# Routing steps moved between units, and one expert stage, the third shared load and the token products moved with them

## The chip, the cores and the metric

The kernel runs on one core of a Trainium2 chip. The metric is device time in microseconds for one execution; lower is better. TensorE is called PE here, VectorE DVE, ScalarE ACT, GpSimd POOL and SyncE SP, as the profile does.

## The reference

One transformer block over x of shape (2, 1024, 512), so 2048 tokens in 16 row tiles of 128, all in float32:

1. mod = silu(c) Wmod gives scales, shifts and gates.
2. h = layernorm(x)(1 + ca) + sa goes through a token shift with a gated projection, a second layernorm, key and value projections, a linear scan over time and an output projection; x gains ga times the result.
3. h = layernorm(x)(1 + cb) + sb goes through a mixture of experts with a shared expert; x gains gb times the result.

The part around the change is step 3:

```python
probs = softmax(x @ Wr); topw, topi = top_k(probs, 4)
shared = silu(x @ Wsg) * (x @ Wsu) @ Wsd * sigmoid(x @ Wse)
pos = running count of each expert over (token, k); valid = pos < 64
xe[expert, pos] += x[tok] * valid
ye = (silu(xe @ Wg) * (xe @ Wu)) @ Wd          # 32 experts, F = 352
out = shared.at[tok].add(ye[sel, pos] * w * valid)
```

The shared expert has 1408 hidden columns, that is 11 chunks of 128.

## The kernel before

**Units.** The shared expert is cut into 4 parts of 2, 3, 3 and 3 chunks of hidden columns, and the tokens into 4 groups of 512. A unit is one part of one group; unit u = 4p + g. Each chunk of a unit has two *halves* (gate and up, `half`, 12 matmuls each of 512 columns, because every operand is split into a high and a low float32r part and three of the four products are made). A unit ends with four *down* products, one per row tile (3 matmuls per chunk). The first chunks of down 0 and down 1 are issued together ahead of the last chunk of down 0. Units 0 to 2 run among the attention steps; from unit 3 on (`EARLY`) they run by themselves, in the loop over `UNITS` that each engine has.

**What the other engines do in a unit.** For each chunk ACT makes silu of gate, DVE multiplies by up (`gate_up`), ACT rounds the product to its high part, and DVE subtracts to get the low part. At the end of a unit DVE makes the low parts of the next group's tokens (`lo_group`, chunks 0 and 1 before `down` 0, chunks 2 and 3 after `down` 2) and adds each down product to the residual, which frees the bank for the down product two later. At the changes of part, DVE also makes the low parts of the next weights (`lo_weights`).

**Routing.** `ROUTE` is unit 4. Around it stand: `top_experts` (best four per token), `experts_ones` (one-hot of experts, DVE), the mask (three additions on POOL, lines 629 to 631, which wait for `ones_ok`), `pairs_before` (a scan on DVE, which waits for the mask), PE's `positions` (two float32 matmuls, waits for `scan_ok`), `counts_picked` and `positions` on DVE (a reduction), `slots` (ten small operations), `pair_ids`, four `slots_of(q)` (a one-hot block 128 x 2048 for each group, in three buffers), PE's eight `slot_tokens(s)` (8 small matmuls each, two per block), `slot_table` (DVE; POOL can then gather the rows of pair 0) and `slot_weights` (five small operations of DVE).

**Expert pairs.** The 32 experts run as 16 pairs. The stages of pair j are gate/up (stage 0, 32 matmuls), the turn of the product (stage 1), and the down product together with the transposes of the rows of pair j + 1 (stage 2). They are spread evenly over `PLACES`: (u, k), with k = 0 to 5 behind each half and k = 6 to 9 behind each down product, of units 6 to 11, from `PAIRS_FROM` on. Every engine has a `pair_stages(u, k)` at these places. From unit 12 (`MERGE`) on the expert rows are gathered and joined.

**SP's queue.** All loads of weights stand in one order in the SP program. For each pair it waits until gate/up of pair j has been done (`eg_full`), issues the four loads of gate/up of pair j + 1, waits for the down product (`ey_full`), issues the down weights, then sends the rows `ye` of pair j and waits until they have landed (`ye_sent`). The weights of part 3 of the shared expert (`load_shared(sp, 3, ...)`, 2.36 MB) are sent in three portions, one in each of the rounds j = 9, 10 and 11, behind the down weights. The load for pair 0 waits for all four blocks, for six of the eight token products and for `slotw_ok`, since `egu` and `ed` share memory with the routing tables.

Of the kernel before, what the change touches and what calls it, by code (L numbers as in the profile page):

```python
# [23 lines left out]
P = 128  # L24
# [34 lines left out]
def build(nc, x, Wk, Wv, Wo, Wts, gate, time_decay, time_first, ln_w, ln_b,  # L59
# [11 lines left out]
    NG = NT // GT  # L71
    NP = E // 2
# [4 lines left out]
    EARLY = NG - 1  # L77
# [9 lines left out]
    wsg_v = Wsg.rearrange("(c p) f -> p c f", p=P)  # L87
    wsu_v = Wsu.rearrange("(c p) f -> p c f", p=P)

    with ExitStack() as ctx:  # L90
# [309 lines left out]
        def splits(p, k):  # L400
            return sum(PARTS[:p]) + p + k
# [10 lines left out]
        ROUTE = EARLY + 1  # L412


        PAIRS_FROM = (6, 6)
        PLACES = [(u, k) for u in range(PAIRS_FROM[0], MERGE) for k in range(2 * PARTS[UNITS[u][0]] + GT)
                  if (u, k) >= PAIRS_FROM]
        STAGES = 3 * NP + 1
# [1 line left out]
        for s in range(STAGES):  # L420
            stages_at.setdefault(PLACES[s * len(PLACES) // STAGES], []).append(divmod(s - 1, 3))

        def load_shared(sp, p, parts=range(3)):
            lo, n = P * sum(PARTS[:p]), PARTS[p]
            for w in parts:
                if w < 2:
                    sp.dma_start(wguN[:, w, :, 0:n * P], (wsg_v, wsu_v)[w][:, :, lo:lo + n * P]).then_inc(w_in, 16)
                else:
                    sp.dma_start(wdN[:, 0:n, :], Wsd[lo:lo + n * P, :].rearrange("(f p) h -> p f h", p=P)).then_inc(w_in, 16)

        with nc.Block() as block:

            @block.sync
            def _(sp):
# [54 lines left out]
                def load_down(j):  # L489
                    for e in range(2):  # L490
                        sp.dma_start(ed[:, e, 0:2, :], Wd[2 * j + e, 0:2 * P, :].rearrange("(c p) h -> p c h", p=P)).then_inc(dn_in, 16)
                        sp.dma_start(ed[0:F - 2 * P, e, 2, :], Wd[2 * j + e, 2 * P:F, :]).then_inc(dn_in, 16)

                for k in range(3):
                    sp.wait_ge(h2_sent[k], 16 * len(range(k, NT, 3)))
                sp.wait_ge(wlo_ok, splits(2, 0))
                load_shared(sp, 2)

                sp.wait_ge(at_ok, NG)
                sp.wait_ge(tok_full, NG - 1)  # L500
                sp.wait_ge(slotw_ok, 1)
                load_gate_up(0)
                sp.wait_ge(tok_full, NG)
                load_down(0)
                sp.sem_inc(ye_free, 1)
                for j in range(NP):
                    if j + 1 < NP:
                        sp.wait_ge(eg_full, j + 1)
                        load_gate_up(j + 1)
                        sp.wait_ge(ey_full, j + 1)  # L510
                        load_down(j + 1)
                    if NP // 2 + 1 <= j < NP // 2 + 4:

                        sp.wait_ge(wlo_ok, splits(3, 0))
                        load_shared(sp, 3, (j - NP // 2 - 1,))
                    sp.wait_ge(ye_ok, j + 1)
                    sp.dma_start(ye_dram[j * P:(j + 1) * P, :], ye[:, :]).then_inc(ye_sent, 16)
                    sp.wait_ge(ye_sent, 16 * (j + 1))
                    sp.sem_inc(ye_free, 1)
# [435 lines left out]
            def _(dve):  # L955
# [273 lines left out]
                def positions():  # L1229
                    link(v.tensor_reduce(pos[:, :, :], picked, AX.X, ALU.add))  # L1230
# [120 lines left out]
                for u, (p, g) in enumerate(UNITS):  # L1351
                    if u < EARLY:
                        continue
                    n, last = PARTS[p], g == NG - 1
                    for f in range(n):
                        pair_stages(u, 2 * f)
                        if u == ROUTE and f == 0:
                            experts_ones()
                        if u == ROUTE + 1 and f == 0:
                            positions()  # L1360
                            slots()
                        if u == ROUTE + 2 and f == 0:
                            slots_of(2)
                        if u == ROUTE + 2 and f == 2:
                            slot_table()
                        gate_up(p, g, f)
                        if u == EARLY and f == 0:
                            top_experts(EARLY)
                        if f == 0 and g == 0 and p:
                            for k in weights_ahead(u - 1)[2:]:  # L1370
                                lo_weights(p, k)
                            lo_weights(p, n)
                        if u == ROUTE and f == 0:
                            pairs_before()
                        if u == ROUTE and f == 1:
                            counts_picked()
                        if u == ROUTE + 1 and f == 0:
                            pair_ids()
                            slots_of(0)
                        if u == ROUTE + 1 and f == 1:  # L1380
                            slots_of(1)
                            slot_weights()
                        if u == ROUTE + 2 and f == 0:
                            slots_of(3)
                        pair_stages(u, 2 * f + 1)
                        for m in joins(u, f):
                            combine(g, m)
                        if last and p + 1 < len(PARTS) and 0 < f < n - 1:
                            lo_weights(p + 1, f - 1)

                    ahead = u + 1 < len(UNITS)
                    if ahead:
                        lo_group(*UNITS[u + 1], chunks=range(0, C // 2))
                    down(p, g, 0)
                    pair_stages(u, 2 * n)
                    down(p, g, 1)
                    pair_stages(u, 2 * n + 1)
                    if weights_ahead(u):
                        lo_weights(p + 1, weights_ahead(u)[0])
                    for m in joins(u, 3):  # L1400
                        combine(g, m)
                    down(p, g, 2)
                    pair_stages(u, 2 * n + 2)
                    if ahead:
                        lo_group(*UNITS[u + 1], chunks=range(C // 2, C))
                    for m in joins(u, 4):
                        combine(g, m)
                    down(p, g, 3)
                    pair_stages(u, 2 * n + 3)
                    if weights_ahead(u):  # L1410
                        lo_weights(p + 1, weights_ahead(u)[1])

            @block.tensor
            def _(pe):
# [297 lines left out]
                for u, (p, g) in enumerate(UNITS):  # L1712
# [3 lines left out]
                    for f in range(n):  # L1716
# [3 lines left out]
                            positions()  # L1720
                        if u == ROUTE + 1 and f == 2:
                            slot_tokens(0)
                        if u == ROUTE + 2 and f == 0:
                            slot_tokens(4)
                        if u == ROUTE + 2 and f == 2:
                            slot_tokens(7)
                        half(p, g, f, 1)
                        pair_stages(u, 2 * f + 1)
                        if u == ROUTE + 1 and f == 2:
                            slot_tokens(1)  # L1730
                        if u == ROUTE + 2 and f < 2:
                            slot_tokens(f + 5)
                    for m in range(GT):
                        down(p, g, m)
                        if u == ROUTE + 1 and m % 2 == 0:
                            slot_tokens(m // 2 + 2)
                        pair_stages(u, 2 * n + m)


# [26 lines left out]
```

## Time and profile before

| | us |
|---|---|
| median of 3 executions | 779.6 (777.24 to 781.01) |
| the profiled execution | 777.24 |
| its span | 775.4 |
| PE busy | 697.3 (90%) |
| DVE busy | 421.2 (54%) |
| ACT busy | 269.1 (35%) |
| POOL busy | 206.1 (27%) |

The time of an execution is the span of the profile and a little more around it. The mean DMA traffic is 144 GB/s over the span; from about 350 to 640 us, where the experts run, most slices of 19.4 us have 260 to 310 GB/s. Busy times of different engines overlap, so they don't add up to the span. A matmul of 512 columns is shown as 0.39 us long, but its successor starts 0.227 us after it; the start times tell the rate. Unit 3 starts at 257 us, unit 4 at 277, unit 5 at 314, unit 6 at 343 and unit 7 at 388.

### The profile page before, as it was taken

The numbers are of one execution on the slowest core, as the hardware profiler recorded it, in microseconds if no ns is written. First come the engines' busy times: TensorE is split into PE (matmuls) and PEld (weight loads), VectorE is DVE, ScalarE is ACT, GpSimd is POOL, SyncE is SP. The second block draws the span as 40 slices with busy tenths as digits, with TensorE's granted clock in tenths as the row PEclk, the third lists the DMA queues.
The fourth block names the chain that finished last, engine by engine and source line by source line (L and its number), as shares of the span: only waits on it lengthen the run. The fifth ranks groups of instructions, "written<-read, shape, count | busy, mean of one in ns | idle before, by whom it ended". The sixth has DMA issues, their size and how long they took to land.

```text
span 775.4 us, 9099 instructions
## 1 busy us (share of the span) xinstructions
PE 697.3 (90%) x3281; PEld 484.1 (62%) x3281; DVE 421.2 (54%) x780; ACT 269.1 (35%) x525; POOL 206.1 (27%) x202
## 2 busy tenths in 40 slices
PE   5888669989888878999899999999998999897995
PEld 3665538767566755878466556655655566785773
DVE  2759756468396695873403423314023135878877
ACT  2444855555645342112124132222231242322320
POOL 0254343534213220000000000000000004788872
PEclk9899986999979998999999999999999999998999
DMA  8650000000131003005588777878888882511111
GB/s 284 235 183 1 0 28 14 28 15 14 42 137 41 28 0 123 0 1 195 188 274 302 275 270 261 291 269 312 294 314 304 279 291 74 147 50 35 42 41 68
DMA packets 48152, 111.45 MB, mean 144 GB/s; under 512 B 9056, under 2 KB 13172, under 8 KB 48108
## 3 DMA queue, kind: packets, MB, share of 16 engines
q1 hardware_dynamic: 41708, 102.46, 37.5%
q0 software_dynamic: 6400, 8.42, 3.8%
q8 instruction: 26, 0.43, 0.2%
q14 instruction: 18, 0.15, 0.1%
HBM read 110.83 MB, written 12.58 MB: 159 GB/s over the span
## 4 chain that ended last, share of the span: by engine, by line
PE 34%; DMA 7%; DVE 5%; issue 4%; POOL 3%; SPq 1%; ACT 1%; POOLq 0%; DVEq 0%
PE bank L1557 13%; PE bank L1612 9%; PE bank L1629 5%; PE bank L1569 5%; DMA expert_rows<-ye 3%; DMA egu<-in_L_ffn_Wu_dram 2%; POOL egu L654 2%; DVE ytmp L1282 1%; DMA xg<-h_rows,slot_tok 1%; PE bank L1600 1%; POOL ed L654 1%; PE bank L1618 1%; DVE prod L1150 1%; DVE prodL L1152 1%; ACT prodH L829 0%
## 5 line engine op out<-in xcount | busy, mean ns | idle before, releaser
L1557 PE MATMUL bank<-xsH,wguH 128*128 128x512 f32 x352 | 145.7, 414 | 7.5 <-DVE xsL L1142 7.3
L1557 PE MATMUL bank<-xsL,wguH 128*128 128x512 f32 x352 | 139.8, 397 | 0.0
L1557 PE MATMUL bank<-xsH,wguL 128*128 128x512 f32 x352 | 139.3, 396 | 0.0
L636 POOL DMA_INDIRECT xg<-h_rows,slot_tok x16 | 15.4, 964 | 311.2 <-PE bank L1600 238.6
L1557 PEld LDWEIGHTS bank<-xsH,wguH 128*128 128x128 f32 x352 | 67.7, 192 | 32.5 <-issue 15.5
L1569 PE MATMUL bank<-wdH,prodH 128*128 128x512 f32 x176 | 76.8, 436 | 10.5 <-DVE prodL L1152 6.1
L1612 PE MATMUL bank<-egu,xeT 128*64 128x352 f32 x512 | 80.4, 467 | 4.3 <-DMA egu<-in_L_ffn_Wu_dram 4.3
L1150 DVE TENSOR_TENSOR prod<-bank,silu 128x512 f32<-128x512 f32 x38 | 26.2, 689 | 100.8 <-PE bank L1557 80.1
L1557 PEld LDWEIGHTS bank<-xsL,wguH 128*128 128x128 f32 x352 | 67.3, 191 | 15.1
L1557 PEld LDWEIGHTS bank<-xsH,wguL 128*128 128x128 f32 x352 | 67.9, 193 | 13.3 <-issue 0.5
L1569 PE MATMUL bank<-wdH,prodL 128*128 128x512 f32 x176 | 71.3, 405 | 0.0
L1569 PE MATMUL bank<-wdL,prodH 128*128 128x512 f32 x176 | 71.3, 405 | 0.0
L829 ACT ACTIVATE prodH<-prod 128x512 fp32r<-128x512 f32 x38 | 24.0, 631 | 135.6 <-DVE prod L1150 135.6
L823 ACT ACTIVATE silu<-bank 128x512 f32<-128x512 f32 x44 | 26.2, 596 | 110.4 <-PE bank L1557 110.2
L1612 PEld LDWEIGHTS bank<-egu,xeT 128*64 128x64 f32 x512 | 35.7, 138 | 45.3 <-issue 39.4
L1275 DVE TENSOR_TENSOR eprod<-bank,esilu 128x352 f32<-128x352 f32 x16 | 8.4, 524 | 89.4 <-ACT esilu L839 89.4
L654 POOL DMA_INDIRECT egu<-expert_rows,y_idx x44 | 49.1, 1116 | 20.5 <-issue 11.9
L1569 PEld LDWEIGHTS bank<-wdH,prodH 128*128 128x128 f32 x176 | 34.4, 195 | 31.0 <-issue 8.3
L1509 PE MATMUL bank<-wtsH,hT 128*128 128x512 f32 x128 | 46.6, 426 | 3.8 <-DVE wtsL L996 3.3
L1142 DVE TENSOR_TENSOR xsL<-h2T,xsH 128x512 fp32r<-128x512 f32 x64 | 42.4, 708 | 12.5 <-ACT xsH L815 12.5
L1171 DVE SCALAR_TENSOR_TENSOR ytmp<-bank,sigma,gate_b 128x512 f32<-128x512 f32 x48 | 35.8, 747 | 20.2 <-PE bank L1569 19.3
L1629 PE MATMUL bank<-ed,epT 128*64 128x512 f32 (+1 forms) x192 | 44.8, 600 | 0.5 <-issue 0.5
(229 smaller groups left out, 1106.7 us busy)
## 6 DMA issues: line engine op xcount, KB each, us to landing
egu<-in_L_ffn_Wg_dram SPq DMA_DIRECT2D x32, 704.0 KB, 5.8
egu<-in_L_ffn_Wu_dram SPq DMA_DIRECT2D x32, 704.0 KB, 7.1
ed<-in_L_ffn_Wd_dram SPq DMA_DIRECT2D x32, 512.0 KB, 6.1
h2T<-in_L_wmod_dram SPq DMA_DIRECT2D x6, 1024.0 KB, 8.2
ed<-in_L_ffn_Wd_dram SPq DMA_DIRECT2D x32, 192.0 KB, 6.7
xres<-in_L_attn_x_dram SPq DMA_DIRECT2D x4, 1024.0 KB, 10.6
h_rows<-ho SPq DMA_DIRECT2D x16, 256.0 KB, 2.0
expert_rows<-ye SPq DMA_DIRECT2D x16, 256.0 KB, 8.3
```

The source lines that it names most:

```text
L636: gp.indirect_dma_start(xg[:, :], None, h2_dram[:, :], bass.IndirectOffsetOnAxis(slot_tok[:, j:j + 1], axis=0)).then_inc(xg_in, 16)
L654: gp.indirect_dma_start(yg[i % NY][:, k, :], None, ye_dram[:, :], bass.IndirectOffsetOnAxis(y_idx[:, i, k:k + 1], axis=0), bounds_check=E ...
L823: a.activation(silu[:, :], gB[:, :], ACT.Silu).then_inc(silu_ok, 1)
L829: a.activation(prodH[f][:, :], src[:, :], ACT.Copy).then_inc(phi_ok, 1)
L1142: v.tensor_tensor(xsL[:, c, :], h2T[:, g, c, :], xsH[:, c, :].bitcast(F32), ALU.subtract).then_inc(xlo_ok, 1)
L1150: v.tensor_tensor(to[:, :], uB[:, :], silu[:, :], ALU.mult).then_inc(prod_ok, 1)
L1171: v.scalar_tensor_tensor(y[:, :], dB[m % 2][:, :], sigma[:, i:i + 1], gate_b[:, i // BT, :], ALU.mult, ALU.mult).then_inc(d_used[m % 2], 1)
L1509: ins = mm.matmul(s_bank[k][:, :], l[:, c, :], r[:, c, :], start=(n == 0), stop=(n == 3 * C - 1))
L1557: ins = mm.matmul(bk[:, :], l[f][:, w, c, :], r[:, c, :], start=(k == 0), stop=(k == 3 * C - 1))
L1569: ins = mm.matmul(dB[m % 2][:, :], l[f][:, m * P:(m + 1) * P], r[f][:, :], start=(f == 0 and k == 0), stop=(f == nf - 1 and k == 2))
L1612: ins = mm.matmul(bk[side, 0:F], xeT[:, c, side], egu[:, e, w, c, :], start=(c == 0), stop=(c == C - 1))
L1629: ins = mm.matmul(eyB[side, :], epT[0:n, c, side], ed[0:n, e, c, :], start=(c == 0), stop=(c == len(FC) - 1))
```

## The change

Six edits, in the order of the diff:

1. `PAIRS_FROM` goes from (6, 6) to (6, 5): the stages are spread over 55 places instead of 54. Of the 49 stages 25 move one place forward, the others stay. The first is behind the last half of unit 6 instead of behind its first down product; the last stays at (11, 8).
2. `load_shared` has no parts any more; the whole of part 3 is loaded at the start of round j = 9, ahead of gate/up of pair 10.
3. The load for pair 0 waits for all eight token products and for `slotw_ok`; the down weights follow it at once.
4. On DVE: `experts_ones` moves from unit 4 (ahead of chunk 0) to unit 3 (behind chunk 1); `pairs_before` from behind to ahead of chunk 0 of unit 4; `positions` from ahead of chunk 0 of unit 5 to behind chunk 2 of unit 4; `slots` to behind chunk 0 of unit 5; `pair_ids` and `slots_of(0)` from behind chunk 0 to behind chunk 1 of unit 5; `slots_of(1)` and `slots_of(2)` to behind chunk 2 of unit 5 (from behind chunk 1 of unit 5 and from ahead of chunk 0 of unit 6); `slot_weights` from behind chunk 1 of unit 5 to behind chunk 1 of unit 6; `slot_table` from ahead of chunk 2 to ahead of chunk 1 of unit 6. `slots_of(3)` stays behind chunk 0 of unit 6.
5. On PE: `slot_tokens` 2 to 5 stand behind the four down products of unit 5 (before: 2 and 3 behind down 0 and 2, 4 and 5 in unit 6).
6. On PE: `slot_tokens(6)` stands behind chunk 0 of unit 6 and `slot_tokens(7)` between the halves of chunk 1 (before: behind chunk 1 and between the halves of chunk 2).

```diff
-        PAIRS_FROM = (6, 6)
+        PAIRS_FROM = (6, 5)
...
-        def load_shared(sp, p, parts=range(3)):
+        def load_shared(sp, p):
...
+                def load_part(p):
+                    sp.wait_ge(wlo_ok, splits(p, 0))
+                    load_shared(sp, p)
...
-                sp.wait_ge(at_ok, NG)
-                sp.wait_ge(tok_full, NG - 1)
+                load_part(2)
+                sp.wait_ge(tok_full, NG)
                 sp.wait_ge(slotw_ok, 1)
                 load_gate_up(0)
-                sp.wait_ge(tok_full, NG)
                 load_down(0)
                 sp.sem_inc(ye_free, 1)
                 for j in range(NP):
+                    if j == NP // 2 + 1:
+                        load_part(3)
                     if j + 1 < NP:
                         sp.wait_ge(eg_full, j + 1)
                         load_gate_up(j + 1)
                         sp.wait_ge(ey_full, j + 1)
                         load_down(j + 1)
-                    if NP // 2 + 1 <= j < NP // 2 + 4:
-
-                        sp.wait_ge(wlo_ok, splits(3, 0))
-                        load_shared(sp, 3, (j - NP // 2 - 1,))
...
                         if u == ROUTE and f == 0:
-                            experts_ones()
-                        if u == ROUTE + 1 and f == 0:
-                            positions()
-                            slots()
-                        if u == ROUTE + 2 and f == 0:
-                            slots_of(2)
-                        if u == ROUTE + 2 and f == 2:
+                            pairs_before()
+                        if u == ROUTE + 2 and f == 1:
                             slot_table()
                         gate_up(p, g, f)
                         if u == EARLY and f == 0:
                             top_experts(EARLY)
+                        if u == EARLY and f == 1:
+                            experts_ones()
...
-                        if u == ROUTE and f == 0:
-                            pairs_before()
                         if u == ROUTE and f == 1:
                             counts_picked()
+                        if u == ROUTE and f == 2:
+                            positions()
                         if u == ROUTE + 1 and f == 0:
+                            slots()
+                        if u == ROUTE + 1 and f == 1:
                             pair_ids()
                             slots_of(0)
-                        if u == ROUTE + 1 and f == 1:
+                        if u == ROUTE + 1 and f == 2:
                             slots_of(1)
-                            slot_weights()
+                            slots_of(2)
                         if u == ROUTE + 2 and f == 0:
                             slots_of(3)
+                        if u == ROUTE + 2 and f == 1:
+                            slot_weights()
...
                         if u == ROUTE + 1 and f == 2:
                             slot_tokens(0)
-                        if u == ROUTE + 2 and f == 0:
-                            slot_tokens(4)
-                        if u == ROUTE + 2 and f == 2:
+                        if u == ROUTE + 2 and f == 1:
                             slot_tokens(7)
                         half(p, g, f, 1)
                         pair_stages(u, 2 * f + 1)
                         if u == ROUTE + 1 and f == 2:
                             slot_tokens(1)
-                        if u == ROUTE + 2 and f < 2:
-                            slot_tokens(f + 5)
+                        if u == ROUTE + 2 and f == 0:
+                            slot_tokens(6)
                     for m in range(GT):
                         down(p, g, m)
-                        if u == ROUTE + 1 and m % 2 == 0:
-                            slot_tokens(m // 2 + 2)
+                        if u == ROUTE + 1:
+                            slot_tokens(m + 2)
                         pair_stages(u, 2 * n + m)
```

## Rows read from the trace of the kernel before

**Rows 1.** timeline of PE, unit 4: start us, us, instructions, [idle before <- releaser]

```profile
293.83 2.04 PE L1651 MATMUL bank<-ed,xeT 128*128 128x512 f32 x2 [7.49 <-DVE ed L1219]
...
297.77 0.39 PE L1557 MATMUL bank<-xsH,wguL 128*128 128x512 f32 x1
```

**Rows 2.** timeline of PE, unit 6

```profile
346.56 1.06 PE L1662 MATMUL bank<-ids,hot 128*128 128x16 f32 x8 [1.05 <-DVE hot L1256]
...
372.06 0.75 PE L1600 MATMUL bank<-ident,xg 128*128 128x128 f32 x4 [2.87 <-DMA xg<-h_rows,slot_tok]
```

**Rows 3.** waits of PE: us in total, times, longest us

```profile
PE bank L1612 <- DMA egu<-in_L_ffn_Wu_dram: 4.3, 3, 2.1
```

**Rows 4.** timeline of DVE, units 3 and 4

```profile
282.45 2.50 DVE L1210 TENSOR_TENSOR egu<-egu,iota_e 128x512 f32<-128x512 f32 x4
...
292.47 1.21 DVE L1219 TENSOR_TENSOR_SCAN ed<-ed 128x512 f32<-128x512 f32 x1
```

**Rows 5.** timeline of POOL, the mask

```profile
285.04 1.31 POOL L629 TENSOR_TENSOR ed<-egu 128x512 f32<-128x512 f32 x1 [26.18 <-DVE egu L1210]
...
288.41 2.38 POOL L631 TENSOR_TENSOR ed<-ed,egu 128x512 f32<-128x512 f32 x1
```

**Rows 6.** chain of waits, PE's pieces in order of time: start us, us, what

```profile
362.12 0.81 PE bank L1662 x8
...
374.01 5.99 PE bank L1612 x32
...
384.67 2.73 PE bank L1629 x12
...
388.08 2.77 PE bank L1557 x12
...
390.84 4.88 PE bank L1612 x32
```

**Rows 7.** stretches: busy us of each engine, then granted clock, DMA share, GB/s

```profile
298.00:299.00 1.00, 1.00 (x6) 0.84 (x5) 0.00 (x0) 0.00 (x0) 0.00 (x0) 1.00 1.08 382
...
349.00:350.00 1.00, 1.00 (x4) 0.81 (x3) 0.00 (x0) 0.00 (x0) 0.00 (x0) 0.50 0.00 0
```

**Rows 8.** timeline of PE, unit 3: a wait for DVE

```profile
273.81 0.51 PE L1569 MATMUL bank<-wdH,prodH 128*128 128x512 f32 x1 [0.21 <-DVE ytmp L1171]
```

**Rows 9.** forms of two DVE lines: shortest/median/longest ns

```profile
L1132 DVE TENSOR_TENSOR wguL<-wguN,wguH x9: 1215/1218/2222, 276.0 to 651.8; 128x1024 fp32r<-128x1024 f32 x9
...
L1136 DVE TENSOR_TENSOR wdL<-wdN,wdH x9: 677/684/2004, 289.3 to 660.1; 128x512 fp32r<-128x512 f32 x9
```

**Rows 10.** timeline of DVE, unit 5

```profile
316.48 2.28 DVE L1230 TENSOR_REDUCE egu<-ed 128x64 f32<-128x2048 f32 x1
...
323.12 1.22 DVE L1246 TENSOR_TENSOR ed<-egu,iota_e 128x1024 f32<-128x1024 f32 x1
...
325.51 2.28 DVE L1256 TENSOR_TENSOR hot<-egu,xeT 128x2048 fp32r<-128x2048 f32 x1
...
331.91 0.21 DVE L1264 TENSOR_REDUCE rmax<-top 128x16 f32<-128x64 f32 x1
...
333.07 0.68 DVE L1150 TENSOR_TENSOR prod<-bank,silu 128x512 f32<-128x512 f32 x1
...
335.07 1.29 DVE L1142 TENSOR_TENSOR xsL<-h2T,xsH 128x512 fp32r<-128x512 f32 x2
```

**Rows 11.** timeline of SP's queue, pair 0 to pair 2

```profile
389.35 0.74 SPq L517 DMA_DIRECT2D expert_rows<-ye  x1
...
397.25 0.34 SPq L487 DMA_DIRECT2D egu<-in_L_ffn_Wg_dram  x1
...
398.58 0.65 SPq L487 DMA_DIRECT2D egu<-in_L_ffn_Wu_dram  x1
```

**Rows 12.** the page, DMA issues: KB each, median us from issue to landing

```profile
egu<-in_L_ffn_Wu_dram SPq DMA_DIRECT2D x32, 704.0 KB, 7.1
...
expert_rows<-ye SPq DMA_DIRECT2D x16, 256.0 KB, 8.3
```

More of the change, by code:

```diff
@@ L421, in build @@
             stages_at.setdefault(PLACES[s * len(PLACES) // STAGES], []).append(divmod(s - 1, 3))
-        def load_shared(sp, p, parts=range(3)):
+        def load_shared(sp, p):
             lo, n = P * sum(PARTS[:p]), PARTS[p]
[L425 to L429, printed above, removed]
+            sp.dma_start(wguN[:, 0, :, 0:n * P], wsg_v[:, :, lo:lo + n * P]).then_inc(w_in, 16)
+            sp.dma_start(wguN[:, 1, :, 0:n * P], wsu_v[:, :, lo:lo + n * P]).then_inc(w_in, 16)
+            sp.dma_start(wdN[:, 0:n, :], Wsd[lo:lo + n * P, :].rearrange("(f p) h -> p f h", p=P)).then_inc(w_in, 16)
         with nc.Block() as block:
@@ L492, in load_down @@
                         sp.dma_start(ed[0:F - 2 * P, e, 2, :], Wd[2 * j + e, 2 * P:F, :]).then_inc(dn_in, 16)
+                def load_part(p):
+                    sp.wait_ge(wlo_ok, splits(p, 0))
+                    load_shared(sp, p)
                 for k in range(3):
                     sp.wait_ge(h2_sent[k], 16 * len(range(k, NT, 3)))
-                sp.wait_ge(wlo_ok, splits(2, 0))
-                load_shared(sp, 2)
-                sp.wait_ge(at_ok, NG)
-                sp.wait_ge(tok_full, NG - 1)
+                load_part(2)
+                sp.wait_ge(tok_full, NG)
                 sp.wait_ge(slotw_ok, 1)
                 load_gate_up(0)
-                sp.wait_ge(tok_full, NG)
                 load_down(0)
```

## The prediction

> **What bounds the kernel now.** I read the page first: PE is busy 90% of the span, so its idle time and the stretches in which it runs at the low clock are what a change of order can move. The waits of PE by cause came next, then PE, DVE and POOL in order of time around the routing (units 3 to 6), then SP's queue. The reader is to see three gaps of PE. In unit 4 it stands 7.49 us until the counting scan on DVE is done, and its first matmul at full speed is only at 297.77 [rows 1]. In unit 6 it stands 1.05 us for the third one-hot block and 2.87 us for the first gathered rows [rows 2]. After that PE is nearly always full up to unit 12; what is left is 4.3 us in three waits for expert weights [rows 3]. The position matmuls cannot start before a chain that passes through POOL: ones on DVE (282.45), mask on POOL (285.04 to 290.79), scan on DVE (292.47) [rows 4, 5].
>
> **What goes.** The ones move from unit 4 to unit 3, the mask follows them, and the scan stands before unit 4's first product. Gate/up products come every 5.5 us (two halves of 2.77 us, [rows 6]), so the scan is ready by the time PE asks: the 7.49 us go. So do the 1.05 us, since the third block is now built in unit 5. The first gather is asked for one chunk (5.5 us) earlier against rows that PE wants one down piece (3.4 us, 15 matmuls at 0.23) earlier, and between the last token batch and the rows lie three halves, 8.3 us, where now there are one half and 15 matmuls, 6.2 us; 2.1 us of the 2.87 are covered by that alone, and no weight load is in flight beside it any more, so I take the rest as gone. Sum of gaps removed: 11.4 us.
> Each of the three is followed by the low clock. After the first the two position matmuls and one ordinary one take 3.94 us (293.83 to 297.77), half of which, 1.9, is the clock. After the second the granted clock is 0.50 [rows 7], that is 1.2 instead of 2.4 GHz, for about 3.3 us: 1.6 us. After the third 32 expert matmuls take 5.99 us instead of 4.88 and what precedes them (372.06 to 374.01) 0.6 more than usual [rows 2, 6]: 1.7 us. With these 5.2 us, 16.6 us go.
>
> **What comes, in order of the units.** The question for each moved DVE piece is when PE wants what stands behind it.
> (a) Ones in unit 3 (2.5 us and a cast of 0.2, [rows 4]). Behind them on DVE are the xsL subtractions for unit 4 and the down products that give PE its banks back. PE already waits there for DVE (0.21 us at 273.81, the first of two such rows, [rows 8]), so there is no slack: +2.7 us. Then the POOL mask runs beside this tight DVE chain. Now it runs beside the weight remainders: a subtraction of 1024 columns takes 2.22 us instead of 1.22, one of 512 takes 2.00 instead of 0.68 [rows 9], together 2.3 us. In unit 3 these 2.3 us fall on PE: 5.0 us in all; bounds 2.7 (POOL disturbs nothing) and 8.4 (POOL's whole 5.7 us, [rows 5], in series).
> The Trainium skill, page "SBUF — State Buffer" (section "Who interferes with whom"), says that a DVE instruction with two SBUF inputs and a GpSimd instruction that reads SBUF exclude each other for the whole instruction. It speaks against moving the mask beside a chain that PE waits for. The two stretched rows agree with it in kind. By it alone (a) would come nearer to 8.4 than to 2.7, and the sum could reach some 3 us more; the sum keeps the 5.0 of the rows.
> (b) The reduction of the positions (2.28 us, [rows 10]) moves from unit 5 to the end of unit 4, ahead of unit 5's subtractions and the down products. PE waits 0.17 us for DVE there today (310.12, the second row of the kind in [rows 8]): +2.3 us.
> (c) Unit 5, first token batch. It needs the pair ids (2.39 us) and the first one-hot block (2.28 us), which now come after the second product instead of the first. From the end of that chunk's second half: product, ScalarE's rounding and remainder 2.1 us (333.07 to 335.07 and the pick-up), 2.4, 2.3, so 6.8 us [rows 10]. PE arrives after one half, 2.77 us: +4.1 us, where it is covered now.
> (d) End of unit 5. DVE builds two blocks (4.5 us) between the third product (2.1) and the subtractions (1.3) and first down product (0.8): the bank that PE's third down piece needs is free 8.6 us after the last half. PE gets there after three batches of 0.81 and 18 matmuls (4.1 us), 6.6 us: +2.1 us. Four batches instead of two stand in unit 5's downs, two instead of four in unit 6; that costs nothing.
> (e) Unit 6: batch 6 stands right behind the first chunk's second half, but the fourth block is built after that chunk's product: 2.1 + 2.3, and nothing of PE lies between: +4.4 us.
> (f) The first expert load. SP starts it at slotw_ok, and the slot weights (1.25 us, 331.91 to 333.07, [rows 10]) now come after the second product of unit 6. Measured from that chunk's end: 2.1 + 1.25 + 0.1, and 8.4 us until all four transfers are in (the last is issued 1.3 us after the first, 397.25 and 398.58, [rows 11], and lands 7.1 us later, [rows 12]), is 11.9. PE wants the weights after two halves (5.5), the row transposes (0.7) and 15 matmuls (3.4), 9.6 us: +2.3 us.
> Gaps added: 5.0 + 2.3 + 4.1 + 2.1 + 4.4 + 2.3 = 20.2 us. Clock: gaps of 1.05 and 2.87 us were each followed by a fall worth 1.6 or 1.7, while the longest wait for weights, 2.1 us [rows 3], was followed by no slow expert matmuls. I take five falls of 1.5, 7.5 us; bounds three (4.5) and six of 1.8 (10.8). Balance up to the first pair: 27.7 - 16.6 = +11.1 us.
>
> **The expert stretch (units 7 to 11).** The 49 stages are spread over 55 places instead of 54; the last, the down product of pair 15, stays at (11, 8), so starting earlier shortens nothing by itself (PE's work is the same and only its waits count). But gate/up of pairs 4, 7, 10 and 13 now stands three down places behind that of the pair before. From one to the next PE has 21 matmuls (4.8), a turn (0.5), a down product (2.73) and transposes (0.7): 8.7 us, where the shortest now is 10.84 (380.00 to 390.84, [rows 6]). The load of the next gate/up waits for the landing of ye: down product ends, ye issued 1.95 us later (384.67 + 2.73, then 389.35, [rows 6, 11]), landed after 8.3 [rows 12], so 10.2 us, which is 1.2 us after the end of gate/up (0.7 + 3.4 + 4.9 = 9.0). Plus 8.4 to land, 9.6: PE waits 0.9 us, at three of the four (the fourth is below): +2.7; bounds 0 and 4.8.
> The whole third load of the shared expert (2.36 MB) now goes into SP's queue ahead of gate/up of pair 10, which is one of the four. At 382 GB/s [rows 7] that is 6.2 us; the wait there is 1.2 + 6.2 + 8.4 - 8.7 = 7.1 us, and 1.5 for the clock after it. Down weights and ye of the next pair land about 4.5 us after the gate/up weights, before PE is through these (4.9), so it is paid once. What goes is the 4.3 us that the three portions cost today. Balance: 2.7 + 7.1 + 1.5 - 4.3 = +7.0 us; bounds +1 (most of the load in spare queue time) and +10.
> From unit 12 on both kernels do the same work, counted from the last pair: nothing.
>
> **Sum.** +11.1 + 7.0 = +18.1 us. The profiled execution took 777.2 us (span 775.4, 1.8 around it) and is the fastest of three; the sum gives 795.3 for it and 797.7 against the median 779.6.
>
> **Rivals.**
> 1. The added DVE waits are covered and only the gaps go (faster). Its place is units 4 to 6, its price -16.6 + 7.0: 770 us. It decides if the one-hot blocks are ready within one half (2.77 us) of the chunk that precedes them; a block and a product are 4.4 [rows 10]. For it: DVE is busy only 54%. Against: each wait is order, not load.
> 2. The lump load costs no more than its portions, and the short intervals none: +11.1 alone, 790.7. For it: DMA is idle for part of each pair's period. Against: the order in SP's queue.
> 3. The clock hardly falls after the added gaps: 7.5 + 1.5 less, 788.7. For it: the 2.1 us wait without a fall. Against: all three routing gaps had one.
> 4. POOL blocks DVE wholly in unit 3, and every short interval costs its bound: +3.4 and +2.1, with 3 us more of clock, 806.
> 5. The earlier start does nothing and all else cancels: about 780. It needs (c) and (e) not to exist.
>
> **How the numbers follow.** Forecast 0.56, rival 2 0.13, rival 3 0.12, rival 4 0.10, rival 1 0.04, rival 5 0.02; 0.03 for a mixture below +4 us. Half a per cent (3.9 us) is about what a measurement of this kernel can tell from no change. Slower 0.92, same 0.03, faster 0.05. The forecast's own range is 790 to 804; with rivals 2, 3 and 4 the range is 786 to 806.
>
> **What would show it.** Right: no wait of PE before the positions; waits of PE for the one-hot blocks near 4 us in unit 5 and again in unit 6, each followed by a granted clock of 0.5; longer waits for DVE in the down pieces of units 3 to 5; one wait of 6 to 8 us for expert weights at pair 10. Wrong: token batches that start without a wait, or a sum of PE's waits for expert weights under 4 us. If the first expert gate/up product starts less than 5 us later than now (373.9, [rows 2]: right behind the gathered rows and three matmuls), the routing part is wrong.

## The result and the profile after

| | before | changed |
|---|---|---|
| median, us | 780.31 (4 runs) | 810.36 (4 runs, 808.41 to 815.47) |
| ratio, 95% interval | | 1.038 (1.0339 to 1.0421) |
| span of the profiled execution | 775.4 | 806.3 |
| PE busy | 697.3 | 708.9 |

The changed kernel is 30 us slower; the forecast was 18 us slower (797.7, range 786 to 806). The direction and most places are right, the size is not, and the measured time is outside the range. The medians are over all executions, while the ratios leave out those that ran over 1.5% above the fastest of their kernel.

The waits of PE in the changed kernel, those that differ (us in total, times, longest):

```profile
PE bank L1609 <- DMA egu<-in_L_ffn_Wu_dram: 18.2, 6, 8.9
...
PE bank L1659 <- DVE hot L1252: 8.6, 2, 4.4
PE bank L1566 <- DVE ytmp L1167: 8.6, 4, 3.9
```

The position wait of [rows 1] is not in the list any more; the wait for weights of [rows 3] has gone from 4.3 to 18.2 us. In order of time, PE's larger gaps from unit 3 on:

```profile
280.21 0.80 PE L1566 MATMUL bank<-wdH,prodH 128*128 128x512 f32 x1 [3.91 <-DVE ytmp L1167]
...
293.54 1.88 PE L1648 MATMUL bank<-ed,xeT 128*128 128x512 f32 x2
...
311.84 0.50 PE L1566 MATMUL bank<-wdH,prodH 128*128 128x512 f32 x1 [2.45 <-DVE ytmp L1167]
...
334.03 1.50 PE L1659 MATMUL bank<-ids,hot 128*128 128x16 f32 x8 [4.22 <-DVE hot L1252]
...
349.35 0.50 PE L1566 MATMUL bank<-wdH,prodH 128*128 128x512 f32 x1 [1.42 <-DVE ytmp L1167]
...
365.48 1.87 PE L1659 MATMUL bank<-ids,hot 128*128 128x16 f32 x8 [4.43 <-DVE hot L1252]
...
389.68 6.33 PE L1609 MATMUL bank<-egu,xeT 128*64 128x352 f32 x32 [4.23 <-DMA egu<-in_L_ffn_Wu_dram]
...
459.63 6.65 PE L1609 MATMUL bank<-egu,xeT 128*64 128x352 f32 x32 [2.44 <-DMA egu<-in_L_ffn_Wu_dram]
...
514.64 4.95 PE L1609 MATMUL bank<-egu,xeT 128*64 128x352 f32 x32 [1.52 <-DMA egu<-in_L_ffn_Wu_dram]
...
575.28 7.39 PE L1609 MATMUL bank<-egu,xeT 128*64 128x352 f32 x32 [8.86 <-DMA egu<-in_L_ffn_Wu_dram]
...
630.46 4.95 PE L1609 MATMUL bank<-egu,xeT 128*64 128x352 f32 x32 [0.99 <-DMA egu<-in_L_ffn_Wu_dram]
```

The reader is to see two families: waits for DVE's routing pieces up to 366 us, and waits for the gate/up weights of pairs 0, 4, 7, 10 and 13 (and one of 0.16 us at pair 1, 405.42). The position matmuls (293.54) have no wait ahead of them. The 32 matmuls of a pair take 4.95 us at full clock, and 6.3 to 7.4 where the clock fell around the gap.

Where the 30.9 us of span lie, from the start times of unit 3, of the first gate/up product of the pairs (pair 0) and of the last (pair 15). PE idle is the stretch less PE's busy time. "Clock" is PE's busy time times (1 - granted clock), summed over stretches of 1 us:

| stretch | before | changed | difference | PE idle | clock |
|---|---|---|---|---|---|
| start to unit 3 | 256.95 | 259.70 | +2.75 | -0.9 | +4.1 |
| unit 3 to pair 0 | 116.99 | 129.98 | +13.0 | 13.3 to 22.0 | 5.8 to 9.6 |
| pair 0 to pair 15 | 262.71 | 278.37 | +15.7 | 5.3 to 15.1 | 1.1 to 5.6 |
| pair 15 to end | 138.75 | 138.25 | -0.5 | | |

The first stretch has the same instructions in all kernels here. In the fourteen profiles of this case it ends between 256.95 and 261.5 us, and the profile of before is the earliest of them; so I don't count the 2.75 us as the change's. The third stretch holds 0.7 us more work, since pair 0 now stands one down piece earlier. The two stretches that the change touches, and the last, make +28.2 us.

### The profile page after: what moved, and what is told of

Same layout as the page of the kernel before. It is cut to its first block, busy times and chain, and to the rows that moved or that the text cites. A ratio compares the mean times of both kernels' runs of the same rounds, so it can differ in the third digit from the quotient of the medians.

```text
span 806.3 us, 9100 instructions
## 1 busy us (share of the span) xinstructions
PE 708.9 (88%) x3281; PEld 491.3 (61%) x3281; DVE 421.5 (52%) x780; ACT 268.8 (33%) x525; POOL 205.8 (26%) x202
## 4 chain that ended last, share of the span: by engine, by line
PE 31%; DMA 11%; DVE 5%; issue 5%; POOL 3%; SPq 2%; ACT 1%; POOLq 0%; DVEq 0%
PE bank L1554 15%; PE bank L1609 9%; DMA egu<-in_L_ffn_Wu_dram 7%; PE bank L1626 4%; DMA expert_rows<-ye 3%; PE bank L1566 3%; POOL egu L650 2%; DVE ytmp L1278 1%; SPq L485 1%; DVE prod L1146 1%; DVE prodL L1148 1%; POOL ed L650 1%; ACT prodH L825 1%; DVE hot L1252 1%; PE bank L1597 1%
## 5 line engine op out<-in xcount | busy, mean ns | idle before, releaser
L1609 PE MATMUL bank<-egu,xeT 128*64 128x352 f32 x512 | 84.8, 487 | 18.2 <-DMA egu<-in_L_ffn_Wu_dram 18.2
L1554 PEld LDWEIGHTS bank<-xsL,wguH 128*128 128x128 f32 x352 | 68.1, 194 | 15.1
```

The source lines that it names most:

```text
L1554: ins = mm.matmul(bk[:, :], l[f][:, w, c, :], r[:, c, :], start=(k == 0), stop=(k == 3 * C - 1))
L1609: ins = mm.matmul(bk[side, 0:F], xeT[:, c, side], egu[:, e, w, c, :], start=(c == 0), stop=(c == C - 1))
```

## The experiments

Theory A throughout is that of the prediction: each moved piece costs PE the wait from where it stands until its data are ready, and the low clock after it. The rivals differ by experiment; theories A1 and A3 of experiments 11 and 12 are guesses at why a load lands late. Each expectation is quoted.

The changed kernel was timed with the first measurement only; the experiments ran later, beside the kernel before (medians 779.66 to 781.31). "Faster than the changed kernel" below is a difference from its median of 810.36. Over all its 29 executions on record the median is 809.53, the range 804.93 to 816.28. So here are three measures side by side, in us against the changed kernel; the third is the profiled execution from the start of unit 3 to the end, which leaves out the first stretch:

| experiment | by medians | by the ratios to before | profile from unit 3 |
|---|---|---|---|
| 2, portions again | -4.7 | -3.2 | -3.2 |
| 3, pairs from (6, 6) | -11.9 | -8.9 | -10.8 |
| 4, routing of units 5 and 6 as before | -16.3 | -13.4 | -13.7 |
| 5, batch 6 later | -6.8 | -4.5 | -6.8 |
| 6, ids and first block earlier | -5.6 | -5.6 | -3.1 |
| 11, down weights held | +3.7 | +6.2 | +2.4 |
| 12, first gather only | -1.9 | -1.4 | -0.2 |

Only for 3 and 4 does the interval of the ratio lie clear of that of the changed kernel (1.0339 to 1.0421). For the others the argument rests on PE's waits in the profiles, not on the times.

**1. The whole third load, alone.** The kernel before with this edit:

```diff
                 for j in range(NP):
+                    if j == NP // 2 + 1:
+                        sp.wait_ge(wlo_ok, splits(3, 0))
+                        load_shared(sp, 3)
...
-                    if NP // 2 + 1 <= j < NP // 2 + 4:
-                        sp.wait_ge(wlo_ok, splits(3, 0))
-                        load_shared(sp, 3, (j - NP // 2 - 1,))
```

> The kernel before with one edit: the third shared part (2.36 MB) stands whole ahead of gate/up of pair 10 in SP's queue instead of in three portions behind the down weights of three rounds. Theory A (the place in SP's queue costs): the pair interval here is the long one (11.5 us from the end of one gate/up to the next, 8.7 in the changed kernel), where in the changed kernel the weights landed 18 us after it; PE waits once, 6 to 7.5 us, the low clock after it costs about 2 us, and the 4.3 us of the portions go: +4 to +5 us, about 784.5. Theory B (the load costs the same bytes wherever it stands): no change, within 1 us of before.

Measured: 785.37 against 781.31, +4.1 us by the medians; by the ratio, 1.0077 (1.0042 to 1.0112), 3.3 to 8.7 us. Its waits of PE for expert weights, where before had three of 4.3 us in all:

```profile
PE bank L1611 <- DMA egu<-in_L_ffn_Wu_dram: 7.5, 2, 6.6
```

The wait of 6.6 us is at pair 10, and the clock fell behind it (its 32 matmuls take 6.81 us). Theory A holds: the load's place in the queue is a cost of its own.

**2. The changed kernel with three portions again** (edit 1 reversed in the changed kernel).

```diff
-                    if j == NP // 2 + 1:
-                        load_part(3)
...
+                    if NP // 2 + 1 <= j < NP // 2 + 4:
...
+                        load_shared(sp, 3, (j - NP // 2 - 1,))
```

> The changed kernel with the third shared part in three portions again. Theory A: the wait of 8.9 us at pair 10 falls to about 2 and the low clock after it (2.4 us) goes, the portions cost their 4.3 us again: about 5 us faster than the changed kernel (810.4), 805. Theory B: no change, 810.

Measured: 805.63 (1.0339, 1.0281 to 1.0396), 4.7 us faster than the changed kernel. The wait at pair 10 is 1.75 us; but pair 13, which now stands at a short interval, waits 5.77 us behind the last portion (none of the portions cost over 2.1 us before). Theory A holds by the waits: all those for weights together fall from 18.2 to 15.3 us. The time alone would not show it. Portions too cost more at short intervals.

**3. The changed kernel with the pair stages from (6, 6).**

```diff
-        PAIRS_FROM = (6, 5)
+        PAIRS_FROM = (6, 6)
```

> The changed kernel with the pair stages from (6, 6) as before. Theory A (short intervals over the down places are shorter than a load): the waits of 0.2, 2.4, 1.5 and 1.0 us and the low clock after the longest (1.7) go, and the wait at pair 10 falls from 8.9 to about 6: some 9 us faster than the changed kernel, 801. Theory B (the earlier start helps or is neutral): 810 or slower.

Measured: 798.43 (1.0266, 1.02 to 1.0331), 11.9 us faster than the changed kernel. Its waits for weights:

```profile
PE bank L1609 <- DMA egu<-in_L_ffn_Wu_dram: 9.2, 2, 6.2
```

These are 3.0 us at pair 0 and 6.2 at pair 10; those at pairs 1, 4, 7 and 13 are gone. One place of 55 costs 9 to 12 us. Starting the pairs earlier bought nothing, because the last pair ends where it did and the shift puts five gate/up products (pairs 1, 4, 7, 10 and 13) behind three down pieces. The loads of pairs 4 and 7 still land 10.6 us after their first issue here, and PE does not wait for them: what the shift changed is the interval, not the load.

**4. The changed kernel with the routing of units 5 and 6 as before.** `slots`, `pair_ids`, `slots_of` and `slot_weights` on DVE and `slot_tokens` on PE stand where they stood; early ones, position reduction, pair stages and load stay. The core of it:

```diff
+                        if u == ROUTE + 1 and f == 0:
+                            slots()
                         gate_up(p, g, f)
...
                         if u == ROUTE + 1 and f == 0:
-                            slots()
-                        if u == ROUTE + 1 and f == 1:
                             pair_ids()
                             slots_of(0)
...
-                        if u == ROUTE + 1:
-                            slot_tokens(m + 2)
+                        if u == ROUTE + 1 and m % 2 == 0:
+                            slot_tokens(m // 2 + 2)
```

> The changed kernel with DVE's slots, pair ids, one-hot blocks and slot weights and PE's token batches in units 5 and 6 where they stood before; early ones, early position reduction, early pairs, the whole load and SP's wait for all token products stay. Theory A (terms c to f of the prediction): PE's waits for the one-hot blocks (8.6 us) and for the first expert weights (4.2) and the down wait of 1.4 go, with about 6 us of low clock; in their place PE waits about 6 us for the first gathered rows, which it now wants before the down pieces, with 1.7 of clock, and 1.05 with 1.6 at the third block: about 9.5 us faster than the changed kernel, 801. Rival: DVE's order in units 5 and 6 is not what costs; 808 to 811.

Measured: 794.05 (1.0208, 1.0144 to 1.0272), 16.3 us faster than the changed kernel, where theory A had 9.5. From unit 3 to pair 0 it takes 117.7 us, 12.3 less: idle falls from 22.0 to 14.2 us (7.8, where 7.2 were expected) and the clock's part from 9.6 to 5.1 (4.5, expected 2.7). The pair stretch is 1.9 us shorter. The mechanism holds; theory A's sum was too small, most of all for the low clock. This run undoes terms (c) to (f) together. The new wait that the edits leave is the one expected, PE now asks for the rows before the down pieces:

```profile
PE bank L1597 <- DMA xg<-h_rows,slot_tok: 5.5, 1, 5.5
```

**5. Batch 6 one half later** (term e), in the changed kernel:

```diff
                         if u == ROUTE + 2 and f == 1:
+                            slot_tokens(6)
                             slot_tokens(7)
...
-                        if u == ROUTE + 2 and f == 0:
-                            slot_tokens(6)
```

> The changed kernel with token batch 6 between the halves of unit 6's second chunk, beside batch 7. Theory A (term e: PE waits for the fourth block from wherever the batch stands until 4.4 us after the first chunk): one half of 2.75 us now lies in that time, so the wait falls from 4.43 to about 1.6 us; some low clock may stay: 2.8 to 4.5 us faster than the changed kernel, about 807. Rival (the routing chain in DVE sets the time of the first gather and of the first load, wherever PE waits): no change, 810.

Measured: 803.59 (1.0322, 1.0289 to 1.0355), 6.8 us faster than the changed kernel. The wait falls from 4.43 to 1.71 us, as expected. From unit 3 to pair 0 that makes 4.2 us. The pair stretch is 2.6 us shorter too, where pair 4's wait is 1.36 instead of 2.44 and its 32 matmuls take 4.95 instead of 6.65; that this part comes from the edit is not shown.

**6. Pair ids and first block one chunk earlier** (term c), in the changed kernel:

```diff
                             slots()
-                        if u == ROUTE + 1 and f == 1:
                             pair_ids()
                             slots_of(0)
```

> The changed kernel with the pair ids and the first one-hot block behind the first chunk of unit 5, where the slots now stand too (term c undone). Theory A: the wait of 4.22 us at the first token batch and its low clock (1.5) go; DVE comes 3.7 us late to the second product, of which PE sees little: 4 to 6 us faster than the changed kernel, about 805. Rival (the 7 us of DVE work in one piece moves the wait to the second and third product): 809 or more.

Measured: 804.80 (1.0308, 1.0272 to 1.0344), 5.6 us faster by the medians. The wait of 4.22 us is 0.99, and the waits for DVE in the down pieces stay at 2.42 and 1.42 us, so the rival's shift of the wait is not there. From unit 3 to pair 0 the profile is only 3.0 us shorter, no more than the wait, and the clock's part is 9.6 us as before: theory A holds for the wait, not for the low clock.

**7. Ones and scan early, alone** (term a), in the kernel before:

```diff
+                        if u == EARLY and f == 1:
+                            experts_ones()
...
                         if u == ROUTE and f == 0:
-                            experts_ones()
+                            pairs_before()
```

> The kernel before with one part of the change: the ones in unit 3 behind the second product, the scan ahead of unit 4's first product. Theory A (terms of the prediction for this part, as the changed kernel's trace has sized them): the position wait of 7.5 us and 1.9 of low clock go, a wait of 3.9 us for DVE in unit 3 comes with part of a fall; from unit 3's start to the end of the positions the changed kernel took 35.7 us and the kernel before 40.6: about 5 us faster than before. Rival (what the position wait gives back is lost again in units 3 and 4): within 1 us of before.

Measured: 777.12 (0.9952, 0.9933 to 0.9972), 3.3 us faster than before by the medians. The position matmuls start 33.8 us after unit 3 (before: 36.9) without a wait, and the wait of 3.91 us in unit 3 is there. From unit 3 to pair 0 it takes 3.5 us less, with DVE's subtraction stretched to 2.35 us as in the changed kernel. This part of the change is a gain, though smaller than the 5 us expected.

**8. The ones right behind the choice of the best four:**

```diff
                         if u == EARLY and f == 0:
                             top_experts(EARLY)
+                            experts_ones()
```

> As the previous kernel, but the ones stand right behind the choice of the four best in unit 3's first chunk, where DVE stands idle 1.3 us before the second product. Theory A: half of the 2.7 us falls into idle time, the wait of 3.9 us in unit 3 becomes about 2.5, and POOL's mask ends before the down pieces' DVE chain has got far: 6 to 7 us faster than before. Rival (any work of DVE ahead of unit 3's end costs its whole length): as the previous kernel, 5 us.

Measured: 777.58 (0.9947, 0.9922 to 0.9972): no better than the kernel of 7, where theory A had 6 to 7 us against before. The wait for `ytmp` falls from 3.91 to 2.03 us, but the one for the second product's low part grows from 0.98 to 2.35. The delay moved instead of falling into idle time; here the rival holds.

**9. Token batches to where their blocks are ready**, on top of 8:

```diff
-                        if u == ROUTE + 2 and f == 0:
-                            slot_tokens(4)
-                        if u == ROUTE + 2 and f == 2:
-                            slot_tokens(7)
                         half(p, g, f, 1)
...
                         if u == ROUTE + 2 and f < 2:
-                            slot_tokens(f + 5)
+                            slot_tokens(2 * f + 4)
+                            slot_tokens(2 * f + 5)
```

> As the previous kernel, and in unit 6 the fifth token product stands behind the second half of the first chunk, with the sixth, and the last two stand behind the second half of the second chunk. Theory A (a piece must stand where its data are ready, and what waits for it wants it early): the waits of 1.05 us at the third block and most of the 2.87 us for the first rows go, and both falls of the clock (1.6 and 1.7): 5 us faster than the previous kernel, 11 to 12 us faster than before. Rival: the expert weights, whose down part is now asked for 2.5 us earlier, delay the gathered rows by as much: 2.7 us faster than the previous kernel.

Measured: 770.64 (0.9878, 0.9854 to 0.9902), 7 us faster than 8 (theory A had 5) and 10 us faster than before. Both waits of [rows 2] are gone: the batches run in pairs, and the rows are there when PE asks.

```profile
347.65 1.85 PE L1661 MATMUL bank<-ids,hot 128*128 128x16 f32 x16
354.94 1.85 PE L1661 MATMUL bank<-ids,hot 128*128 128x16 f32 x16
365.63 0.64 PE L1599 MATMUL bank<-ident,xg 128*128 128x128 f32 x4
```

**10. The portions moved**, on top of 9, to rounds 7, 9 and 10.

```diff
-                    if NP // 2 + 1 <= j < NP // 2 + 4:
+                    if j in (NP // 2 - 1, NP // 2 + 1, NP // 2 + 2):
...
-                        load_shared(sp, 3, (j - NP // 2 - 1,))
+                        load_shared(sp, 3, ((NP // 2 - 1, NP // 2 + 1, NP // 2 + 2).index(j),))
```

> The fastest kernel so far (tokens too, 770.6) with the three portions of the third shared part in rounds 7, 9 and 10 instead of 9, 10 and 11, so that what they delay is gate/up of pairs 9, 11 and 12, whose intervals are the longer ones. Theory A: the waits of 1.2 and 3.1 us for expert weights fall to under 1 together, and what low clock followed goes: 2 to 4 us faster, 767. Rival (portions cost what their bytes cost): within 1 us, 770.

Measured: 769.80 (0.9859, 0.9832 to 0.9886), not to be told from 9. The wait at pair 13 (3.1 us) went, but pairs 11 and 12 still wait (1.4 and 0.8) and pair 7 has a new one (0.9): 3.2 us in all where 9 had 5.1. By the time the rival holds.

**11. The down weights held back** until gate/up has landed, in the changed kernel. This and the next ask why that load took longer than the forecast's 8.4 us.

```diff
                         sp.wait_ge(ey_full, j + 1)
+                        sp.wait_ge(gu_in, 64 * (j + 2))
                         load_down(j + 1)
```

> The changed kernel, in which SP also waits for the landing of gate/up of pair j + 1 before it issues that pair's down weights. Theory A1 (at the short intervals the down weights and ye share the DMA engines with gate/up still in flight and stretch its landing from 8.4 to 10.9 us): the waits of 2.4, 1.5, 1.0 and 8.9 us fall by 1 to 2 us each and the low clock after the first goes, some 5 us faster than the changed kernel (810). Rival A2 (only the gathered rows, or the queue alone, stretch it, and ye now leaves later): the same waits or longer ones, 810 or slower.

Measured: 814.09 (1.0459, 1.0418 to 1.0499). The waits are 2.68, 1.60, 9.48 and 2.01 us: not shorter. At pair 4 the weights were asked for at 450.03 and PE starts at 460.59, 10.6 us, with no down weights in flight (the gathers still ran). Down weights in flight are not needed for the late landing.

**12. All gathers but the first left out**, in the changed kernel; every pair multiplies the rows of the first.

```diff
-                for j in range(NP):
-                    if j:
-                        pool.wait_ge(et_full, 2 * j - 1)
+                for j in range(1):
...
-                    pe.wait_ge(xg_in, 16 * (j + 1))
+                    pe.wait_ge(xg_in, 16)
```

> The changed kernel without the gathers of rows for pairs 1 to 15: every pair works on the rows of pair 0, the rest is unchanged. Holding back the down weights did not shorten the landing of gate/up at pair 4 (10.6 us). Theory A3 (the gather, which at the short intervals is asked for while gate/up is in flight, stretches it): the landing falls to about 9.3 us, the waits at pairs 4, 7, 10 and 13 by 1 us or more each, the fall of the clock after pair 4 goes: 4 to 6 us faster than the changed kernel (810.4), 805. Rival (the load takes this long by itself, and the forecast's 8.4 us was a median over both up loads of a pair, not the landing of the last): the waits stay within 0.5 us, 809 to 811.

Measured: 808.50 (1.0362, 1.0334 to 1.0391), 1.9 us faster. From the first issue of the load to PE's start pass 10.6 us at pair 4 and 10.8 at pair 7 (11.0 and 10.7 in the changed kernel). PE's waits for these weights fall from 18.2 to 15.2 us in all; pair 10 still waits 8.0, pair 7 1.57 and pair 4 1.45, and the fall of the clock at pair 4 is gone. The pair stretch is 3.8 us shorter; the time hides it, because from unit 3 to pair 0, with the same waits to 0.03 us up to the last of 4.43, this profile lost 4.4 us more to the low clock. So the gathers cost something in the pairs, and yet the load takes more than 8.4 us without them.

## Why the prediction was wrong in size

| step | forecast | measured |
|---|---|---|
| position wait, third block, first rows | -11.4 | gone, all three (-11.4) |
| (a) ones and mask in unit 3 | +5.0 | +4.6 (from unit 3 to 279.24 and 286.57) |
| (b) position reduction | +2.3 | +2.3 (0.17 to 2.45) |
| (c) first token batch | +4.1 | +4.2 |
| (d) two blocks at the end of unit 5 | +2.1 | +1.4 |
| (e) batch 6 | +4.4 | +4.4 |
| (f) first expert weights | +2.3 | +4.2 |
| clock, unit 3 to pair 0 | +2.3 | +3.8 |
| short intervals (pairs 1, 4, 7, 13) | +2.7 | +5.1 |
| whole load at pair 10 | +7.1 | +8.9 |
| portions' waits gone | -4.3 | -4.3 |
| clock in the pairs | +1.5 | +4.5 |

The measured terms make 27.7 us; (a) holds a little low clock that stands in the row of the clock too.

Terms (b), (c) and (e) are within 0.1 us of their rows, and experiments 5 and 6 shrank two of them to 1.7 and 1.0 us by moving just that step. Terms (b), (d) and (f) have no experiment of their own: (d) and (f) go with the others in experiment 4, and (b) rests on its row (0.17 to 2.45 us). Term (a) was right with its disturbance: in unit 3 the subtraction beside POOL's additions takes

```profile
277.15 2.35 DVE L1138 TENSOR_TENSOR xsL<-h2T,xsH 128x512 fp32r<-128x512 f32 x2
```

where it took 1.29 alone, and two residual sums take 1.24 and 1.07 instead of 0.69: 2.0 us, against the 2.3 taken from [rows 9]. What the Trainium skill states, page "SBUF — State Buffer" (section "Who interferes with whom"), is that a DVE instruction with two SBUF inputs and a GpSimd instruction that reads SBUF contend for an exclusive lock. The trace agrees with it in kind: three DVE instructions were stretched, by 0.4 to 1.1 us each, and POOL's additions took 1.63 to 1.88 (the first took 1.31 in [rows 5]). The upper bound of term (a), POOL's whole 5.7 us in series, did not come.

**The first step that failed is the landing time of a gate/up load.** I took 8.4 us: 1.3 us between issues and a median of 7.1 ([rows 12]). That median is over both up loads of each pair, while PE waits for the last one. The trace of before had the right figure; for the four loads of pair 3, issued from 413.71 us on, it shows

```profile
DMA to landing us min/median/max: 4.0/6.0/7.9
```

The last is issued 1.33 us after the first and lands 7.9 us later, 9.2 in all; over pairs 1 to 15 of before it is 9.1 to 10.9 us. In the changed kernel, measured from first issue to PE's start it is 10.2 us at pair 0, 9.4 at pairs 1 and 13, 11.0 at pair 4 and 10.7 at pair 7. In the kernel before this was hidden because the shortest interval is 10.84 us. The same 8.4 stands in (f), in the short intervals and in the whole load; together these came out 6 us above the forecast. Two smaller errors ran the other way and hid part of it: between the gate/up products PE has 9.2 us of work, not 8.7, and ye landed 0.4 to 1.2 us earlier than assumed. The forecast also left out pair 1, whose interval is as short (0.16 us). Why a load takes 9.4 us at some pairs and 11 at others stays open: pair 4 keeps 10.6 us in experiment 11, without down weights in flight, and in 12, without gathers. No run leaves out both.

At pair 10 the chain of waits of the changed kernel shows the load in the queue (start us, us, what):

```profile
550.11 7.27 DMA expert_rows<-ye
...
557.47 0.37 SPq L425
...
560.79 14.44 DMA egu<-in_L_ffn_Wu_dram
...
575.28 7.39 PE bank L1609 x32
```

From the first issue (557.47) to PE's start are 17.8 us, where the forecast had 6.2 + 8.4 = 14.6. That ye had landed 0.9 us earlier than assumed, and PE's 0.5 us more of work, gave some back.

**The second step is the low clock.** I took six falls of 1.5 us in all. Behind the long wait at pair 10 the granted clock stays at 0.50 from 570 to 580 us, half of it with PE at work:

```profile
571.00:572.00 1.00, 0.00 (x0) 0.00 (x0) 0.00 (x0) 0.00 (x0) 0.00 (x0) 0.50 0.99 406
...
579.00:580.00 1.00, 1.00 (x6) 0.33 (x4) 0.00 (x0) 0.00 (x0) 0.00 (x0) 0.50 0.07 27
```

(columns as in [rows 7]). That fall alone is 2.4 us, and a second came at pair 4. From unit 3 on the profiles of experiments 3, 4 and 5 are 10.8, 13.7 and 6.8 us shorter, for 9.0, 7.8 and 2.7 us of waits removed; in experiment 4 the clock's part was measured, 4.5 us.

Added up, the forecast missed 1.9 us between unit 3 and pair 0 and 8.7 between pair 0 and pair 15 (0.7 of these are the down piece). The last stretch gives back 0.5. The 28.2 us of the profiles lie within what the interval of the ratio allows (26.5 to 32.9 us); the other 1.9 us of the medians' 30.05 are not assigned. Of the rivals the fourth, with its 806, was nearest, and two of its three parts came: the short intervals cost 5.1 us (it had 4.8) and the clock 4.5 more than forecast (it had 3). The third did not: POOL did not block DVE wholly. Rival 2 is refuted by experiments 1 and 3, rival 3 by the clock's rows. Of the signs named ahead all came but one: the wait at pair 10 is 8.9 us, not 6 to 8.

## What to carry to other kernels

Ask of every moved piece two things, when its data are ready and when its consumer asks, and count in units of the bottleneck engine's work between them: one half of 2.75 us decided terms (c) and (e). When a schedule spreads stages evenly over places, check that places are equally long: one more place at the start left five loads only 9.2 us of PE's work to land behind, and they took 9.4 us and more. For a wait on several transfers use the landing of the last one, not a median over all, and take a queue's place as a cost of its own.

## What was not expected of the hardware

A gap of 8.86 us was followed by 4.9 us of work at the low clock (575.28 to 580.2), while a wait of 2.12 us before (at 601.79) and one of 1.52 us here (at 514.64) were followed by none, and one of 2.44 us (at 459.63) by about 3.3 us of it: the cost of a gap of 1 to 3 us is its own length in one case and more than half as much again in the next. The same wait does not always cost the same: that of 1.42 us in the down pieces of unit 5 (349.35) was followed at the full clock here, while in the profile of experiment 12 (351.18, also 1.42 us) the granted clock stayed at 0.50 for some 9 us of work. The stretch ahead of unit 3, with the same instructions, took 256.95 to 261.5 us in different profiles, so a single profile of this kernel does not tell 3 us there from nothing.
